# An eight-core chain of attention and expert layers: products of ones out of the prologue, four angle steps behind the first norm's power, two vector operations and one scaling moved

## The diff under test

- `warm` calls of the prologue are gone: 8 products ahead of the turn of `ctx`, 2 behind it, 4 behind `qq`, 4 behind `v`, 3 behind the first `qt` turns. Those of the gated layer stay.
- GpSimd's four steps from the rounded turns to the reduced angles come behind the power of the first norm instead of ahead of it.
- The third turn of queries, `("qt", 2)`, goes to bank 0 instead of bank 5. ScalarE copies the fourth turn of keys out (`keep "k", 3`) behind unit 1 instead of behind unit 0.
- GpSimd's first scaling of the gated weights waits until the second batch's `xt1` has been copied out.
- On VectorE the last residual and its variance come ahead of the first product of the gated layer, and the last norm's application ahead of `bounded` and `rounded` of that product.

```diff
-        ("warm", 0): [0], ("warm", 7): [7], "ct": [7], ... ("qt", 2): [5], ("qt", 3): [7], "kt": [0], "qt": [1],
+        ("warm", 0): [0],  "ct": [7], ... ("qt", 2): [0], ("qt", 3): [7], "kt": [0], "qt": [1],
...
     pool.tensor_tensor(t.rstd[:], t.var[:], t.half[:], ALU.pow).then_inc(t.sem("ln_rstd_ready"), 1)
-    rope.bounded_angles(pool)
+    rope.reduced_angles(pool)
...
     def multiply(self, pe, moe, vis):
-        pe.wait_ge(sem("ones_ready"), 1)
-        warm(pe, self.t, WARM)
...
-        warm(pe, self.t, 2)
...
         ps.fill(last, ("qq",))
-        warm(pe, t, 4)
...
         ps.fill(last, ("v",))
-        warm(pe, t, 4, 7)
         for g in range(2):
             self.turn(pe, "qt", g)
-        warm(pe, t, 3, 7)
...
-            if n == 0:
+            if n == 1:
                 self.keep(act, "k", 3)
...
     def angles(self, pool):
...
         c.step(pool, pool.tensor_scalar(tmp[:], tmp[:], ROUND, ROUND, ALU.add, ALU.subtract))
+
+    def reduced_angles(self, pool):
+
+        sem, c, angle, both, tmp, high = self.t.sem, self.t.pool, self.angle, self.both, self.tmp, self.high
         c.do(pool.tensor_scalar(high[:], tmp[:], -TWO_PI_HI, 0.0, ALU.mult, ALU.add))
         c.step(pool, pool.tensor_scalar(tmp[:], tmp[:], -TWO_PI_LO, 0.0, ALU.mult, ALU.add))
         c.step(pool, pool.tensor_tensor(both[:], high[:], angle[:].unsqueeze(1).to_broadcast([P, 2, NB, NFREQ]), ALU.add))
         c.step(pool, pool.tensor_tensor(both[:], both[:], tmp[:], ALU.add))
-
-    def bounded_angles(self, pool):
-
-        sem, c, both = self.t.sem, self.t.pool, self.both
         c.do(pool.tensor_scalar(both[:, 0], both[:, 0], float(np.pi / 2), PI_IN, ALU.add, ALU.min))
...
         inverse_root(pool, t, 1, 1)
+        self.t.ps.wait_emptied(pool, ("xt1", 1))
         chunks.scale(pool, 0)
...
-        gated.multiplied(dve, 0, 0)
         self.residual(dve, 1)
         norm_variance(dve, t, t.x[3], 1)
+        gated.multiplied(dve, 0, 0)
...
     def vector(self, dve):
         t = self.t
+        norm_apply(dve, t, t.x[3], t.xn[3], 1, t.sem("ln3_ready"))
         self.bounded(dve, 0, 0)
         self.rounded(dve, 0, 0)
-        norm_apply(dve, t, t.x[3], t.xn[3], 1, t.sem("ln3_ready"))
         self.multiplied(dve, 0, 1)
```

More of the change, by code:

```diff
@@ L41 @@
 NE = 5
-WARM = 8
 VW = HD0 + 1
@@ L186, in program @@
     t.ps = Banks(nc, es, ring=range(6), own={
-        ("warm", 0): [0], ("warm", 7): [7], "ct": [7], "kk": [2], "qq": [3], "v": [6], "xt": [4, 5], ("kt", 1): [4], ("qt", 1): [5], ("qt", 2): [5], ("qt", 3): [7], "kt": [0], "qt": [1],
+        ("warm", 0): [0],  "ct": [7], "kk": [2], "qq": [3], "v": [6], "xt": [4, 5], ("kt", 1): [4], ("qt", 1): [5], ("qt", 2): [0], ("qt", 3): [7], "kt": [0], "qt": [1],
         "top": [2, 3], "score": [4, 5, 0], "mix": [6], "neg": [7], "at": [7], "proj": [7], "idle": [1], "k1": [2, 3], "v1": [1, 3],
@@ L813, in angles @@
     def angles(self, pool):
-        t, sem, c = self.t, self.t.sem, self.t.pool
-        angle, both, tmp, high = self.angle, self.both, self.tmp, self.high
+        t, sem, c, angle, tmp = self.t, self.t.sem, self.t.pool, self.angle, self.tmp
         pool.wait_ge(sem("pos_loaded"), 16)
```

## What the kernel has to compute

```python
x = x + _L0_xattn_ref(_layernorm(x), ctx_1024, pos, pos, Wq, Wkv, Wout, bout)   # 32 heads of 8, axial rope
x = x + _L0_ffn_ref(_layernorm(x), ...)        # 8 experts, top 2, a shared expert, a core product
x = x + _L1_xattn_ref(_layernorm(x), ctx_1024, mask, Wq, Wk, Wv, Wo)            # 16 heads of 128, 8 kv heads
x = x + _L1_ffn_ref(_layernorm(x), w_gating, w_linear)   # gated, operands rounded to fp8 (e4m3)

def _layernorm(x, eps=1e-05):
    return (x - mean(x)) / sqrt(var(x) + eps)
def apply_axial_rope(x, pos):
    ang = pos[..., :, None] * freqs
    out = stack([x1 * cos(ang) - x2 * sin(ang), x1 * sin(ang) + x2 * cos(ang)], axis=-1)
```

## The kernel as it stood

| | us |
|---|---|
| median of 3 runs | 149.24 (149.22 to 149.44) |
| the profiled execution's own time | 149.43 |
| its span, slowest core (core 0) | 147.6 |
| spans of the eight cores | 145.8 to 147.6 |

### Its profile

The page is one execution under the profiler, slowest core; times in us unless marked ns, Lnnn a source line. Parts: engine busy times, 40 slices in busy tenths (PEclk is TensorE's granted clock), DMA queues, the critical chain, the costliest instruction groups (busy, mean ns, idle before and its releaser), DMA issues.

```text
span 147.6 us, 3097 instructions; the slowest of 8 cores (145.8 to 147.6 us)
## 1 busy us (share of the span) xinstructions
PE 137.7 (93%) x1068; PEld 120.3 (82%) x1068; DVE 104.4 (71%) x274; ACT 92.9 (63%) x258; POOL 50.8 (34%) x106
## 2 busy tenths in 40 slices
PE   7679999999998989899998999999999998999991
PEld 7568956677897669889997798999999997989870
DVE  6427886686963986848877268998798797825781
ACT  4652693397986998598430367876657565766361
POOL 5680166789655626091001022221311313200100
PEclk9999999999999999999999999999999999999999
DMA  4579999999789300000000000000000000000002
GB/s 100 153 236 290 257 314 242 286 355 333 260 313 333 151 0 0 4 0 0 0 4 2 0 0 0 2 4 0 0 0 4 0 0 0 7 0 2 0 4 71
DMA packets 2848, 13.77 MB, mean 93 GB/s; under 512 B 784, under 2 KB 1552, under 8 KB 2192
## 3 DMA queue, kind: packets, MB, share of 16 engines
q1 hardware_dynamic: 2416, 13.55, 29.4%
q10 hardware_dynamic: 416, 0.02, 0.2%
HBM read 13.30 MB, written 0.26 MB: 92 GB/s over the span
## 4 chain that ended last, share of the span: by engine, by line
PE 70%; DVE 12%; ACT 8%; issue 3%; DMA 2%; POOL 2%; DVEq 0%; POOLq 0%
PE bank L1439 9%; PE bank L1477 7%; PE bank L1109 5%; PE bank L1450 5%; PE bank L601 4%; PE bank L1468 4%; PE bank L579 3%; PE bank L1026 3%; ACT hidden L1184 3%; PE bank L1092 3%; PE bank L1368 2%; PE bank L568 2%; DMA pos<-in_pos 2%; PE bank L386 2%; PE bank L490 2%
## 5 line engine op out<-in xcount | busy, mean ns | idle before, releaser
L1552 POOL TENSOR_TENSOR vision_probs<-vision_probs,vision_den 128x256 f32<-128x256 f32 x16 | 9.8, 612 | 29.9 <-DVE vision_den L1579 29.9
L1439 PEld LDWEIGHTS bank<-xt,vis 128*128 128x128 f32 x128 | 16.5, 191 | 1.7 <-ACT queries L1500 0.8
L1439 PE MATMUL bank<-xt,vis 128*128 128x128 f32 x128 | 17.0, 276 | 0.0
L1477 PE MATMUL bank<-vis,vision_mixed_t 128*128 128x256 f32 x64 | 16.3, 379 | 0.0
L1513 ACT ACTIVATE vision_probs<-vision_scores,vision_top 128x129 f32<-128x129 f32 x32 | 12.5, 394 | 2.4 <-DVE vision_top L1574 2.4
L379 POOL TENSOR_TENSOR ln_rstd<-ln_var,minus_half 128x1 f32<-128x1 f32 x6 | 3.3, 554 | 30.1 <-DVE ln_var L365 30.1
L1477 PEld LDWEIGHTS bank<-vis,vision_mixed_t 128*128 128x128 f32 x64 | 12.2, 190 | 1.6
L941 DVE TENSOR_REDUCE top<-bank 128x4 f32<-128x512 f32 x16 | 10.9, 687 | 2.8 <-PE bank L579 2.7
L1506 ACT ACTIVATE vision_mixed_t<-bank 128x256 f32<-128x256 f32 x16 | 6.1, 382 | 10.2 <-PE bank L1468 10.2
L1184 ACT ACTIVATE hidden<-bank,bias 128x128 f32<-128x128 f32 x42 | 11.5, 392 | 1.6 <-PE bank L1092 1.5
L386 PE MATMUL bank<-ones 128*128 128x128 f32 x70 | 11.2, 319 | 1.1 <-DVE ones L851 1.1
(11 more groups left out here) (206 smaller groups left out, 342.1 us busy)
## 6 DMA issues: line engine op xcount, KB each, us to landing
vis<-in_vis SPq DMA_DIRECT2D x1, 4096.0 KB, 30.2
gated_raw<-in_gated SPq DMA_DIRECT2D x1, 3072.0 KB, 13.3
moe<-in_moe SPq DMA_DIRECT2D x2, 1344.0 KB, 12.0
vis<-in_vis SPq DMA_DIRECT2D x1, 1024.0 KB, 11.0
front<-in_front SPq DMA_DIRECT2D x3, 256.0 KB, 4.9
moe<-in_moe SPq DMA_DIRECT2D x1, 520.0 KB, 12.5
rows<-in_rows SPq DMA_DIRECT2D x1, 388.0 KB, 19.2
x<-in_x SPq DMA_DIRECT2D x1, 256.0 KB, 3.5
```

Of the source, the lines that this page charges most:

```text
L1439: last = pe.matmul(o[:, r * P:(r + 1) * P], self.weight("wq", k * H1 + g * REP + r, P), self.xt[b][:, k * P:(k + 1) * P], start=k == 0, st ...
L1477: last = pe.matmul(o[:, 0:D], self.zt[s % self.NT][:, r * P:(r + 1) * P], self.weight("wo", g * REP + r, D), start=g == 0 and r == 0, stop ...
L1552: pool.tensor_tensor(p, p, self.den[:, s, :].unsqueeze(2).to_broadcast([P, REP, P]), ALU.mult).then_inc(sem("attention_ready"), 1)
```

## On the chip

Run time went down by 1.3%.

The changed kernel takes 147.02 us (median; three of its four executions 146.94 to 147.07) against 149.23 us (148.38 to 149.44); the ratio is 0.9869 with a 95% interval of 0.9827 to 0.991. That is 2.2 us faster, with 1.3 to 2.6 us inside the interval.

The account below looks back on a forecast made before the run. One chain up to the first tops product, then TensorE's list, was taken to bound the kernel; 1.84 + 0.6 + 0.55, about 3.0 us, less 0.4, gave 146.6 us, range 145.3 to 148.2.

Parts of the forecast that it names:

- The power: First norm's power on GpSimd in the prologue: freed of four angle steps ahead of it, everything after moves up 1.17 us.
- the moved angles are still in time: Prologue, GpSimd: the four angle steps put behind the power still finish before the sine is wanted.
- The products of ones: TensorE, prologue: only the last group delays the first tops product, about 0.67 us; earlier groups mostly cover waits for the rotation.
- Bank and copy order: Unit 1's scores start about 0.6 us sooner in bank 0, its exponentials fill ScalarE's 2.25 us hole; 0.6 us in all.
- The second norm: Its application, 1.03 us beside GpSimd's scaling, takes an estimated 0.45 with the two held apart; gain about 0.55 us.
- The tail: Behind the last projections, ending at 135.04 us: the residual can't start earlier, so moving it gains nothing.
- The discount: 0.4 us taken off the gain for waits coming up elsewhere: weights landing and a later rise of TensorE's clock.
- The rival of 150.2 us: Without fillers, gaps may keep TensorE's clock low into the first units, costing some 4 us; slower was given 0.09.

## Review

### Why the prediction came out right in time, and which of its steps did not

The change made the kernel 2.2 us faster, 149.23 to 147.02 us; 146.6 was predicted, with a range of 145.3 to 148.2. **The main cause is that the first norm's power no longer waits behind angle steps**: with those four steps moved alone, and nothing else of the change, the kernel took 147.28 us, and 149.10 without it, 1.8 us less. The second part is the scaling held back, 0.69 us. The products of ones left out cost about 0.3 us on balance once the angle steps are moved, and the bank and copy order gives nothing. Not all of the 1.8 us is the shorter wait: about 1 us of it, an estimate, is TensorE running more of the prologue at its high level (2.4 GHz against 1.2), as the bullets on the power and on the ones show.

- **The power.** Predicted: 1.17 us, the time from the first moved step to the power. In the profiled executions it started 1.37 us earlier on the slowest core, at 5.64 us against 7.01, since it stopped waiting for steps that themselves wait for the positions' transfer, and waits for the variance instead. On the eight cores it started between 6.27 and 7.07 us before and between 5.63 and 5.80 after. The mechanism was right, and so was the step that the moved angles are still in time: the rotation on the changed kernel's slowest core starts at 9.81 us, when the keys' product is there, and the sine was made by 8.77. Its size was short for two reasons. The prediction took the moved steps for the whole wait (1.17 against 1.37 us). And it did not count what an earlier power does for TensorE: with the angle steps moved alone, the slowest core's power started 1.14 us earlier and its first tops product 2.16 us earlier, because its transposes took 0.86 instead of 1.11 us and its query product 2.67 instead of 3.43.

- **The products of ones: the step that failed.** Predicted: the three ahead of the first tops product cost 0.67 us, the others mostly cover waits and are free to go. The late ones were judged rightly: with the eleven products behind the query product and the turns put back alone, the changed kernel took 147.59 us, 0.57 more. In the profiled executions the slowest core of the changed kernel needs 11.38 us from the start of the power to the first tops product, that of the kernel before 12.11. The ten early ones, ahead of the norm, were taken as worth nothing, and they were worth 0.87 us: with those put back alone it took 146.15 us. They bring TensorE to its high level near 5 us on most cores. In the profiled execution of the kernel before, the transposes of the norm came behind 2.0 to 2.4 us of idle time and no core ran the query product at the high level from its start. With the early ones back beside the earlier power, whose start is at 5.63 to 5.88 us, the idle time is 0.4 to 1.4 us, and five of eight cores have the level: the eight records of their query product then start near 8.4 us and take 1.89 to 1.97 us, against a start at 9.5 and 2.42 to 3.43 us in the changed kernel. So the change took the early ones out just when they had begun to pay. All told the ones left out cost about 0.3 us (0.87 - 0.57). The gain of the early ones was not to be seen in the profile of the kernel before, but its cause was: the query product there ran at the low level (eight records in 3.43 us) on a core that had done sixteen records of ones before it. The cores' spans also lie closer now, 0.9 us apart instead of 1.8: with only the ones left out of the kernel before they lay 0.8 us apart, with only the angle steps moved 1.4, so this is not the power's doing alone.

- **Bank and copy order: a second step that failed.** Predicted: 0.6 us. Measured: none; with both put back the changed kernel took 147.03 us. From unit 0's scores to unit 1's it is 2.07 us instead of 2.40, half of what was predicted, but unit 2's need a bank whose last content is copied out by the same ScalarE instruction, and from unit 0's scores to unit 2's it is 4.89 us either way. The step failed where it stopped following the chain at unit 1: the time gained there became a wait one unit later.

- **The second norm.** Predicted: 0.55 us, as the application would fall from 1.03 to about 0.45 us. It fell to 0.41, and with the scaling let go again the kernel took 0.69 us more. By the Trainium skill's page SBUF — State Buffer, section "SBUF: two separate sides", VectorE and GpSimd share one port pair, and an instruction that holds it blocks the other engine for its whole length. The trace agrees: the application alone is 0.41 us, with the 0.83 us scaling beside it 1.02, and it ends 0.14 us behind the scaling.

- **The tail.** Predicted: nothing gained. From the last projections to the last norm's application it is now 4.01 us, 3.88 before: GpSimd's power ahead of the application lasted 0.68 us instead of 0.55. VectorE had steps of the gated product beside it in both kernels, not the same ones. The loss of 0.13 us is read from the two traces alone; the order was not run by itself, and why the power was longer is open.

- **The discount.** 0.4 us was taken off for weights landing and for a later rise of the clock. No wait for weights shows on TensorE ahead of the first units. The level did cost something, as the 0.87 us above. The rival of 150.2 us, TensorE at the low level into the first units, did not come about: behind the query product each core's turns ran at the high level, eight records in 1.10 us or less, though gaps of up to about 1 us stood between them. By the Trainium skill's page TensorE: Matmul & The Clock Gate, section "Part 1: The HAM clock gate", the moment of the rise varies from run to run for one and the same kernel. The traces show it vary from core to core too: in one execution of the kernel before it fell inside the query product on five cores (2.58 to 2.83 us for its eight records) and behind nearly all of it on three (3.34 to 3.43 us).

The sum from the experiments: 1.8 us (angle steps) + 0.69 (scaling) - 0.3 (ones) + 0 (banks) = 2.2 us, what was measured. It holds in this order only, because the early ones pay only beside the earlier power. Left out first, from the kernel before, all the ones together gave 0.7 us (148.41 against 149.10); then 1.4 us remain to 147.02, and less the scaling's 0.69 the angle steps are worth about 0.7 us, an estimate, as they were not moved alone in a kernel without ones. So about 1.1 us of their 1.8 hangs on ones that the change took out, and it gave that away again. The prediction's 2.6 us lies near the 2.2 because errors cancel, which is luck: 0.6 us too much for the banks and about 1.0 for the ones, against 0.6 too little for the power, 0.1 for the scaling, and the 0.4 taken off.

### What to carry to other kernels

A filler's worth depends on the wait behind it, so when the chain that it bridges is shortened, try the fillers again, each group by itself: here the late group cost 0.57 us and the early group gained 0.87, and leaving out both hid it. Put nothing that waits for one transfer ahead of what another chain needs: here four short steps held the first norm's power back by 0.5 to 1.4 us, by another amount on each core. Where two parts of a change act on the same wait, run each with and without the other before giving either a price: the same ones gave 0.7 us when taken out of the kernel before and cost 0.3 once the power came earlier. A hole filled on an engine is a gain only if the next claim on its bank, one step later, moves too.

### What the runs showed of the hardware that was not expected

- TensorE's high level can be won and lost within the first 8 us. What decides is more than the length of the gap: with the angle steps moved alone one core kept the level over 1.65 us of idle time ahead of the norm's transposes, and with the early ones put back another lost it behind 0.63 us. In that last execution the two cores that rose first (their sixteen records of ones took 3.45 and 3.48 us, where core 2 took 3.78) are two of the three that ran the keys' product (`kk`) at the low level; the third had not risen when it ran the transposes (1.12 us for four records). But rising first does not decide either: the core that kept the level over 1.65 us had risen as early (3.45 us). What sets this is left open. The level is worth 1.1 us at the first tops product of a core (15.35 against 16.44 us).
- The granted clock shows a level that was lost, and not one that was never reached. On core 1 of the kernel before it reads 0.92, 0.50 and 0.59 from 7 to 8.5, 8.5 to 10 and 10 to 12 us, where that core fell back and rose again. On core 0, which had not risen, it reads 1.00 in the same stretches, and the half rate stands in the records' durations alone (four `kk` records in 1.91 us, against 1.03 at the high level). So a core's mean of 0.984 to 0.987, in the kernel before, with the angle steps moved alone and with the early ones back, marks a core that had risen and fallen back; a mean of 0.995 to 1.000 stands both for a core that kept the level and for one that rose late.
- By that mark some cores kept the level in other executions of the kernel before: of the 240 spans of cores in 30 of its executions beside the experiments, 71 read 1.000 and lie at 144.6 to 146.0 us, where those at 0.984 to 0.988 lie at 145.8 to 147.1. None of these was traced, and in each execution some core's span was 146.5 us or more.
